# Feed-forward products moved from the last stage of a transformer block into its first

### Which function is being tuned?

```python
xn = layernorm(x)
# attention
Q, K, V = xn @ WQ + bQ, xn @ WK + bK, xn @ WV + bV       # 16 heads of 16
A = softmax(where(causal, Q @ K.T / 4, -1e5))
att = sum_over_heads(A @ V) @ WO + 16 * bO
# feed-forward: m1 and m2 are outer products of tokens 1..16 of the batch
h = gelu(xn @ W1.T + scale * (xn @ m1.T) + b1)
ffn = h @ W2.T + scale * (h @ m2.T) + b2
out = x + att + ffn
```

### What does the change do?

The function `front` takes the place of `project` and `OwnWeights`. In each of its slots PE computes the hidden products of chunk i - 2, the projections of chunk i, the output products of chunk i - 2 and the transposes of chunk i + 1; ACT has the gelu of chunk i - 2 as well, and DVE adds x and stores the sum y in DRAM. The weights of a batch are put together on DVE (`add_rows`). The first group's Q and K are loaded in slot 8 and no longer at the end of the stage. `attend` loses the loading and preparing of feed-forward weights at its start. `feed` loads y and the heads' results, sums the heads, transposes, multiplies with WO and adds y. Loops are written out.

```diff
+LAG = 2
+XT = LAG + 1
...
+def front(nc, const, x, weights, qk_scr, v_scr, lt_scr, y_scr, group0, stored):
...
+        g = sb("g", [P, HT, CH])
+        y = [sb(f"y{u}", [P, TT, D]) for u in range(2)]
+        psT = [ctx.enter_context(nc.psum_tensor(f"psT{d}", [P, CH], F32)) for d in range(KD)]
+        psQK = [ctx.enter_context(nc.psum_tensor(f"psQK{k}", [P, CH], F32)) for k in range(2)]
+        psH = [ctx.enter_context(nc.psum_tensor(f"psH{k}", [P, CH], F32)) for k in range(2)]
+        psVY = [ctx.enter_context(nc.psum_tensor(f"psVY{k}", [P, 2, D], F32)) for k in range(2)]
...
+                load_x(0)
+                load_x(1)
+                load_own(0)
+                for i in SLOTS_ALL:
+                    if 0 <= i - LAG:
+                        load_y(i - LAG)
+                    if 1 <= (i + 2) // CB < B and (i + 2) % CB == 0:
+                        load_own((i + 2) // CB)
+                    if i + 1 < NCH and (i + 1) % CB == 0:
+                        first_rows((i + 1) // CB)
+                    if i + 3 < NCH:
+                        load_x(i + 3)
+                    if 0 <= i < NCH:
+                        store_qkv(i)
+                    if i == GROUP0_SLOT:
+
+                        sp.wait_ge(qk_stored, 16 * 4 * CB)
+                        load_qk(sp, qk_scr, 0, group0)
+                    if 0 <= i - LAG:
+                        store_y(i - LAG)
...
+                def gelu(m):
+                    if m >= 1:
+                        act.wait_ge(y_made, 2 * m)
+                    for k in range(HT):
+                        act.wait_ge(h_ready, HT * m + k + 1)
+                        nc.scalar.activation(g[:, k], psH[k % 2][:], ACT.Gelu, bias=b1c[:, k:k + 1]).then_inc(g_ready, 1)
+
+                for i in SLOTS_ALL:
+                    if 0 <= i - LAG:
+                        gelu(i - LAG)
+                    if i + 1 < NCH:
+                        root(i + 1)
+                    if i == -1:
+                        biases()
+                    if 0 <= i < NCH:
+                        out(i)
+                    if i + 1 < NCH:
+                        turned(i + 1)
...
+                def projections(m):
+                    u = m % XT
+                    if m == 0:
+                        pe.wait_ge(w_loaded, 16 * W_DMAS)
+                    pe.wait_ge(xnT_ready, m + 1)
+                    for k in range(4):
+                        if 4 * m + k >= 2:
+                            pe.wait_ge(qk_out, 4 * m + k - 1)
+                        for d in range(KD):
+                            ins = pe.matmul(psQK[k % 2][:], w_sb[:, k // 2, d, (k % 2) * P:(k % 2 + 1) * P], xnT[:, u, d],
+                                            start=d == 0, stop=d == KD - 1)
+                        ins.then_inc(qk_ready, 1)
+                        if k % 2 == 1:
+                            half = k // 2
+                            if m > LAG:
+                                pe.wait_ge(y_ready, 2 * (m - 1 - LAG) + half + 1)
+                            elif m >= 1:
+                                pe.wait_ge(v_out, 2 * (m - 1) + half + 1)
+                            for t in range(k - 1, k + 1):
+                                for d in range(KD):
+                                    ins = pe.matmul(psVY[half][:, t % 2], xnT[:, u, d, t * P:(t + 1) * P], w_sb[:, 2, d],
+                                                    start=d == 0, stop=d == KD - 1)
+                            ins.then_inc(v_ready, 1)
+
+                def hidden(m):
+                    b, u = m // CB, m % XT
+                    for k in range(HT):
+                        if HT * m + k >= 2:
+                            pe.wait_ge(g_ready, HT * m + k - 1)
+                        if m % CB == 0:
+                            pe.wait_ge(eff1_ready, KD * (b + 1))
+                        for d in range(KD):
+                            ins = pe.matmul(psH[k % 2][:], eff1[b % 2][:, d, k * P:(k + 1) * P], xnT[:, u, d], start=d == 0, stop=d == KD - 1)
+                        ins.then_inc(h_ready, 1)
+
+                def outputs(m):
+                    b = m // CB
+                    pe.wait_ge(g_ready, HT * (m + 1))
+                    if m % CB == 0:
+                        pe.wait_ge(eff2_ready, b + 1)
+                    for half in range(2):
+                        if m + LAG < NCH:
+                            pe.wait_ge(v_out, 2 * (m + LAG) + half + 1)
+                        else:
+                            pe.wait_ge(y_ready, 2 * (m - 1) + half + 1)
+                        for t in range(2 * half, 2 * half + 2):
+                            for k in range(HT):
+                                ins = pe.matmul(psVY[half][:, t % 2], g[:, k, t * P:(t + 1) * P], eff2[b % 2][:, k], start=k == 0, stop=k == HT - 1)
+                        ins.then_inc(y_made, 1)
+
+                for i in SLOTS_ALL:
+                    if 0 <= i - LAG:
+                        hidden(i - LAG)
+                    if 0 <= i < NCH:
+                        projections(i)
+                    if 0 <= i - LAG:
+                        outputs(i - LAG)
+                    if i + 1 < NCH:
+                        turn(i + 1)
...
+                def add_rows(b):
+
+                    w1, w2 = eff1[b % 2], eff2[b % 2]
+                    dve.wait_ge(own_loaded[b % 2], 32 * (b // 2 + 1))
+                    dve.wait_ge(even_loaded, 16 * (b + 1))
+                    dve.wait_ge(odd_ready, b + 1)
+                    for c in range(KD):
+                        for i in range(RANKS):
+                            at = slice(D * i, D * (i + 1))
+                            ins = nc.vector.scalar_tensor_tensor(w1[:, c, at], even[:, i], odd[:, c, i:i + 1], w1[:, c, at], ALU.mult, ALU.add)
+                        ins.then_inc(eff1_ready, 1)
...
+                for i in SLOTS_ALL:
+                    if i + 1 < NCH and i < LAG:
+                        inverse(i + 1)
+                    if i == 0:
+                        dve.wait_ge(w_loaded, 16 * W_DMAS)
+                    if i + 2 < NCH:
+                        statistics(i + 2)
+                    if i + 1 < NCH and i >= LAG:
+                        inverse(i + 1)
+                    if 0 <= i < NCH:
+                        split(i)
+                    if 0 <= i - LAG:
+                        finish(i - LAG)
+                    if 0 <= i < NCH and i % CB == 0:
+                        add_rows(i // CB)
...
-                own.load(sp, *weights)
...
-                pool.dma_start(own.scale_c[:], scale.broadcast_to([P, 1])).then_inc(own.scale_loaded, 16)
-                pool.wait_ge(own.scale_loaded, 16)
-                pool.wait_ge(own.w_loaded, 16 * own.W_DMAS)
-                own.prepare(pool, pool_alone, 0)
...
+                    sp.dma_start(y[m % 4][:], y_scr[m]).then_inc(y_loaded[m % 4], 16)
...
+                    if m >= 3:
+                        sp.wait_ge(zs_ready, m - 2)
+                    sp.dma_start(zn_in[m % 3][:].rearrange("p q t w -> p q (t w)"),
+                                 zn_scr.rearrange("(b q) c p t w -> b c p q (t w)", q=QB)[b, c]).then_inc(z_loaded[m % 3], 16)
...
+                for i in range(NCH + 2):
+                    if i < NCH:
+                        load(i)
+                    if i >= 2:
+                        store(i - 2)
...
-                with pool.Fori(1, B) as b:
-                    own.prepare(pool, pool_alone, b)
...
-                def outputs(b, c):
-                    m, u = b * CB + c, c % 2
-                    pe.wait_ge(g_ready, HT * (m + 1))
+                def outputs(m):
                     pe.wait_ge(zT_ready, m + 1)
-                    if c == 0:
-                        pe.wait_ge(own.eff2_ready, b + 1)
                     for t in range(TT):
-                        if late(m, 1) or t >= 2:
-                            pe.wait_ge(y_ready, TT * m + t - 1)
-                        to = ps_y[t % 2][:, 0:D]
-                        pe.matmul(to, zT[u][:, t * P:(t + 1) * P], own.wo[:], start=True, stop=False)
-                        for k in range(HT):
-                            ins = pe.matmul(to, g[u][:, k, t * P:(t + 1) * P], eff2[:, k], start=False, stop=k == HT - 1)
-                        ins.then_inc(y_made, 1)
-
-                pipelined(pe, (hidden, 0), (outputs, 1))
+                        if m >= 1:
+                            pe.wait_ge(y_ready, TT * m + t - 3)
+                        pe.matmul(ps_y[t][:, 0:D], zT[m % 2][:, t * P:(t + 1) * P], wo[:], start=True, stop=True).then_inc(y_made, 1)
+
+                pe.wait_ge(ones_set, 4)
+                pe.wait_ge(wo_loaded, 16 * 3)
+                for i in range(NCH + 1):
+                    if i < NCH:
+                        turn(i)
+                    if i >= 1:
+                        outputs(i - 1)
...
+                def gather(m):
+                    dve.wait_ge(z_loaded[m % 3], 16 * (m // 3 + 1))
```

(169 more changed lines are left out.)

534 lines of the change are left out of this document (240 added, 294 removed).

### What did one profiled run look like?

The page is one execution under the profiler, slowest core; times in us unless marked ns, Lnnn a source line. Parts: engine busy times, 40 slices in busy tenths (PEclk is TensorE's granted clock), DMA queues, the critical chain, the costliest instruction groups (busy, mean ns, idle before and its releaser), DMA issues. The chain is left out here.

```text
span 2474.1 us, 77247 instructions
## 1 busy us (share of the span) xinstructions
PE 2311.9 (93%) x29024; PEld 1078.4 (44%) x29024; DVE 1672.8 (68%) x3383; ACT 1404.7 (57%) x2950; POOL 418.6 (17%) x835
## 2 busy tenths in 40 slices
PE   7995599999999999999999999999999899999999
PEld 4552133343333434334333343443433366656566
DVE  5775688888878888888888888889895111111111
ACT  4442067777767777677776777777778611111110
POOL 4551411110111101111011110111101310303000
PEclk9997599999999999999999999999999999999999
DMA  6889511212212222122121211222100221212111
GB/s 197 266 262 201 93 37 46 44 43 42 49 43 43 47 41 49 41 43 49 38 49 42 47 47 39 49 45 45 30 8 9 90 86 37 84 67 68 68 68 34
DMA packets 110873, 166.08 MB, mean 67 GB/s; under 512 B 14450, under 2 KB 90628, under 8 KB 110532
## 3 DMA queue, kind: packets, MB, share of 16 engines
q1 hardware_dynamic: 107780, 156.18, 24.5%
q0 software_dynamic: 1248, 4.28, 0.5%
q10 hardware_dynamic: 1504, 0.92, 0.1%
HBM read 100.90 MB, written 60.29 MB: 65 GB/s over the span
## 5 line engine op out<-in xcount | busy, mean ns | idle before, releaser
L723 ACT ACTIVATE pr<-sc 128x512 f32<-128x512 f32 (+3 forms) x2560 | 1181.6, 542 | 505.5 <-PE sc L766 498.8
L840 DVE CUSTOM_DVE_ANT_0 ring<-ring,mask 128x640 f32<-128x640 f32 (+7 forms) x1024 | 901.8, 909 | 96.8 <-PE ring L746 82.2
L746 PE MATMUL ring<-ks,qs 96*32 96x512 bf16 (+3 forms) x11008 | 733.1, 345 | 71.5 <-DVE mx L840 30.7
L766 PE MATMUL sc<-qs,ks 99*32 99x512 bf16 (+3 forms) x10240 | 751.9, 351 | 36.7 <-ACT pr L723 19.6
L783 PE MATMUL pv<-pr,vq 128*17 128x512 f32 (+3 forms) x5120 | 581.4, 530 | 11.1 <-POOL pr L696 11.1
L838 DVE TENSOR_REDUCE mx<-ring 128x1 f32<-128x896 f32 (+4 forms) x512 | 489.2, 955 | 81.1 <-PE ring L746 70.8
L766 PEld LDWEIGHTS sc<-qs,ks 99*32 99x32 bf16 x10240 | 260.0, 95 | 518.3 <-ACT pr L723 341.5
L696 POOL TENSOR_SCALAR_AFFINE_SELECT pr<-pr 128x256 f32<-128x256 f32 x512 | 208.3, 407 | 1429.0 <-ACT pr L723 1426.1
L746 PEld LDWEIGHTS ring<-ks,qs 96*32 96x32 bf16 x11008 | 251.1, 96 | 437.1 <-DVE mx L840 183.1
L1050 DVE TENSOR_TENSOR y<-ps_y,x_res 128x256 f32<-128x256 f32 x64 | 27.2, 425 | 438.8 <-PE ps_y L1005 438.8
L967 ACT ACTIVATE g<-ps_h,b1c 128x512 f32<-128x512 f32 x128 | 88.2, 689 | 389.0 <-PE ps_h L984 389.0
(11 more groups left out here) (64 smaller groups left out, 854.8 us busy)
## 6 DMA issues: line engine op xcount, KB each, us to landing
qk_scr<-parts SPq DMA_DIRECT2D x64, 384.0 KB, 4.8
qs<-qk_scr SPq DMA_DIRECT2D x96, 256.0 KB, 4.0
ks<-qk_scr SPq DMA_DIRECT2D x96, 256.0 KB, 4.1
v_scr<-vp SPq DMA_DIRECT2D x64, 136.0 KB, 3.2
vq<-v_scr SPq DMA_DIRECT2D x16, 544.0 KB, 3.6
x_in<-in_x SPq DMA_DIRECT2D x16, 512.0 KB, 4.0
xnT_scr<-xnT SPq DMA_DIRECT2D x16, 512.0 KB, 2.8
zn_scr<-zn SPq DMA_DIRECT2D x64, 128.0 KB, 1.8
```

What stands on the lines that cost most here:

```text
L723: nc.scalar.activation(pr[h // 2][s % 2][:, h % 2, q0:], sc[bank(u, s, h)][:, q0:], ACT.Exp).then_inc(exp_done, 1)
L746: ins = pe.matmul(pair[q:q + COLS, at + k1:at + k1 + w], qs[of][0:KROWS, h, t * P + q:t * P + q + COLS], ks[of][0:KROWS, h, k0 + k1:k0 + k ...
L766: ins = pe.matmul(sc[bank(u, s, h)][k:k + COLS, q0:], ks[u][:, h, j * P + k:j * P + k + COLS], qs[u][:, h, c * CH + q0:(c + 1) * CH], star ...
L840: ins = nc.vector.tensor_tensor_reduce(out=piece, in0=piece, in1=mask[:, MW - keys:MW], scale=1.0, scalar=NEG, op0=ALU.add, op1=ALU.max, a ...
```

### What were the times without the change?

| what | before |
|---|---|
| median of the runs | 2477.41 us |
| profiled execution, its span | 2475.76 us, 2474.1 us |
| PE busy | 2311.9 us, 93% |
| DVE busy | 1672.8 us, 68% |
| ACT busy | 1404.7 us, 57% |
| `project`: PE works until | about 209 us |
| `project`: products of Q and K, of V, and transposes on PE | 116.2, 57.9 and 17.5 us |
| PE idle, waiting for the first group's Q and K | about 209 to 233 us |
| DVE busy with the first group's maxima, 235 to 290 us | 49 us |
| first scores of `attend` | about 292 us |
| PE idle in the first group, waiting for a mask that POOL applies | 11.1 us |
| last work of `attend`, first of `feed` | about 1949 us |
| granted TensorE clock, 215 to 315 us | 0.50 |

### What was predicted before the run?

PE was taken to bound both outer stages: first stage 686, passage to the first scores 66, rest of attention 1642 and last stage 132 make 2526, plus 2 around the span: 2528 us, between 2498 and 2556.

### Faster or slower?

The edit cost 1.0% of the run time.

The changed kernel takes 2501.53 us (median of 4 runs, 2499.86 to 2504.73), the kernel before 2476.43 us on the same occasion (4 runs, 2474.7 to 2480.3). The ratio is 1.0102, with a 95% interval from 1.0088 to 1.0116: slower by 25 us. The forecast was 2528 us.

A forecast was written before the change was run, and what follows sets the result against it.

The forecast's parts named there:

- none of the moved products is hidden: First stage: PE is already busy 47.48 of 50 us, so the moved 466.7 us of products add fully to it.
- The length of the first stage, 686 us: First stage: 658 us of PE work, 18 us of present idle time and about 10 more, ending at 686 instead of 209.
- The passage to the first scores, 66 us: Between the stages: Q and K already loaded, maxima start at once, set by DVE; 66 us to first scores instead of 83.
- The start of the attention, 15 us to be won: Behind the maxima: POOL's weight-preparing stall and some half-clock time go away; 1657 becomes about 1642 us.
- The last stage, 132 us with 8 us a round: Last stage: each chunk becomes a serial round of DVE sum, PE transposes and product, DVE add; 132 us instead of 524.5.
- The way to the other side: Overlapping rounds, last stage 75 us, no loss in first slots, maxima 61: 2456 us; chance of faster by over 0.2% 0.09.

### Why was the prediction right in direction and 27 us too high?

**Main cause.** The change is slower because the feed-forward products, moved to the first stage, are hidden there by nothing, while the work that stays in the last stage loses the products it used to be mixed with. The first stage got 451.8 us longer, the last one only 399.1 us shorter. What stayed (sum over heads, transposes, product with WO, add) was 54 to 62 us of PE's time in an otherwise full stream; alone it takes 125.4 us, in rounds of 7.19 us a chunk in which DVE, PE and DVE work one after the other and PE is granted half its clock. The difference of 53 us between the two stages outweighs the 29 won around the start of the attention. That this remainder decides the sign was shown by a run that only moved the add one chunk further behind the sum, with more buffers: its last stage took 89.6 us and the kernel 2464.41 us, faster than the kernel before (ratio 0.995, 0.9933 to 0.9966).

**That none of the moved products is hidden: right.** PE's busy time in the first stage rose by 445.6 us and the stage by 451.8. With half of the hidden products left out the stage ended 87 us earlier, out of 103 us that the group was less busy; the rest went into a longer wait for ACT.

**The length of the first stage, 686 us: the term that was mis-sized.** It measured 661.0, and these 25 us are about the whole error; the others (last stage 7 us and passage 3 us too long, attention 7 us too short) nearly cancel, which is luck. The step that failed was to add 466.7 us for the moved products, the busy times of their two groups in the old last stage, to a stage that ended at 209, and 10 us of new idle time. PE's busy time in the stage grew by 445.6 us, 21 less, and its idle time by 6.2, 4 less. The 21 us have two parts. The groups of the new first stage add up to 649.2 us and those of the old one to 191.6, so by groups it grew by 457.6 and not 466.7: the output products were busy 223.8 us in their new place and 238.1 in the old. And the busy times of neighbouring groups overlap: windows show 631.9 us for the 649.2 and 186.2 for the 191.6, so that 12 us more of the growth are counted twice. The forecast was a small difference of two large terms, +477 and -392.5: an error of 5% in the first doubled the net change.

**The passage to the first scores, 66 us: the length right, the reason not.** It took 63.0. The maxima took what they took before, 61.4 against 61.8, set by DVE (52 us busy in both) and with PE at the half clock in both. The gain is that PE stands still for 1.6 us ahead of them and not 22.1. The prediction gave as the reason that the first group's Q and K are already loaded. They were in the kernel before as well, by 211 us, and PE began at 231.3: its load held up the last stores, POOL waited 21.4 us for them before the last split, and the stage ended only with the stores behind that. The new kernel has that load in the middle of the stage and no splits in its last two slots. With the load put behind the last store of the stage, PE stood still for 29.7 us and the kernel took 2529.89 us: its place matters. How the gain over the old place divides between the two was not shown.

**The start of the attention, 15 us to be won: half of it came.** The 11.1 us in which PE waited for POOL are gone, and when DVE scales the first results the new kernel is 12.7 us ahead of the old one, both measured from their first scores (20.4 and 33.1 us behind them). At the last ones 8.3 us of the lead are left, and 7.8 at the end of the stretch. The rest of the lead is lost in small steps over the 1600 us between. PE's waits for the maxima that DVE makes, 33.2 us here against 27.6 before, are 5.6 us longer, which is about what is missing; why they are was not tried.

**The last stage, 132 us with 8 us a round: right, 125.4 and 7.19.** The serial round was read correctly from the order of the instructions. That the clock would fall was only allowed for; the granted clock is 0.50 through the stage. In a single undisturbed round it is worth about as much as the order: with filler products on PE it came back to 0.89 on average, transposes and product fell from 4.74 to 2.6 us and such a round to 5.0 us, against 4.66 with the other order. The kernel with the fillers took 2484.28 us, since most of its rounds waited for loads or for a clock that had fallen again. The Trainium skill, TensorE: Matmul & The Clock Gate, What's actually happening, says that the throttled state is the default and that activity releases it. The traces agree: 0.50 with PE at work 60% of the stage, 0.89 with the fillers. But it stayed at 0.50 in the reordered stage with PE marked busy in 20 of 20 us, so the busy share of a row alone doesn't foretell it.

**The way to the other side**, rounds that overlap in a last stage of 75 us and a faster kernel: right as a direction. The changed kernel's order doesn't allow it; the reordered one came to 89.6 us, and did end below the kernel before.

### What carries over to other kernels?

Before products are moved out of a stage, price what stays behind alone: small steps that cost a full engine some 54 to 62 us in its stream cost 125 us as a stage of their own, through the serial round and the clock. When such a stage remains, order it so that an engine's next piece doesn't wait for the result of the last one (here one more chunk of lag on DVE, with the buffers for it, took 36 us off). Take the length of a full stage from windows, not from the sum of its groups: here the groups of the new first stage add up to 649.2 us and the window has 631.9. And when an engine stands still between two stages, look at what the stage's last instruction waited for, not only at what the next one needs: here a load issued early, but ahead of the last stores, held up those stores.

### What did the runs show of the hardware that was not expected?

The load of Q and K for a group (12 transfers of 256 KB) is slow though the queues are full: with the loads of the first two groups under way it was 137 GB/s at a DMA share of 0.99, and in the kernel before 122 GB/s at 1.02 (195 to 200 us), where the last stage's transfers of 512 KB moved 332 to 339 GB/s at 1.02. A share near 1 says that the queues are occupied, not that they deliver. What is issued behind such a load is held up with it: four stores of 384 KB took 24 us to land. Why the load is slow was not tried.

In the reordered last stage PE is marked busy without a gap from 2391 to 2455 us, and the granted clock is 0.50 all that time; in the one with fillers it was 0.89 with PE busy 92.4 of 110.4 us. The difference between them in the rows is what PE runs: products and transposes of 18 rows or columns in the first, 128 x 128 ones among them in the second. Whether that is the cause was not tried.
